# FFN stages: outputs in two PSUM banks for even and odd batches, and the router's products in the bank of the turned x

**Trace summary.** The page is one execution under the profiler, slowest core; times in us unless marked ns, Lnnn a source line. Parts: engine busy times, 40 slices in busy tenths (PEclk is TensorE's granted clock), DMA queues, the critical chain, the costliest instruction groups (busy, mean ns, idle before and its releaser), DMA issues.

```text
span 1643.7 us, 44009 instructions
## 1 busy us (share of the span) xinstructions
PE 1519.1 (92%) x16999; PEld 915.6 (56%) x16999; DVE 1212.3 (74%) x4155; ACT 894.6 (54%) x1452; POOL 360.7 (22%) x532
## 2 busy tenths in 40 slices
PE   2898999999999997899998999999999997999999
PEld 0344444444444443566665577777777765666665
DVE  1988998989988996577777466666666655787775
ACT  1376776767777765444343355555555552444442
POOL 3244454444444433100001000000000001100000
PEclk9799999999999999999999999999999997999999
DMA  4645445454444331222222100000000001332332
GB/s 80 117 69 91 86 68 67 65 70 66 72 64 66 63 60 28 52 54 75 68 62 52 27 3 3 3 3 4 3 3 3 3 3 27 77 86 69 99 82 77
DMA packets 80461, 85.11 MB, mean 52 GB/s; under 512 B 12188, under 2 KB 62332, under 8 KB 80252
## 3 DMA queue, kind: packets, MB, share of 16 engines
q1 hardware_dynamic: 77780, 80.62, 25.7%
q10 hardware_dynamic: 2472, 1.67, 0.6%
HBM read 5.87 MB, written 4.19 MB: 6 GB/s over the span
## 4 chain that ended last, share of the span: by engine, by line
PE 71%; DVE 11%; DMA 5%; issue 4%; ACT 4%; SPq 3%; POOL 1%; ACTq 0%; DVEq 0%; POOLq 0%
PE f_ps_out L1210 8%; PE f_ps_gate L1197 7%; PE f_ps_up L1200 7%; PE l_ps_attn L1692 6%; PE ps_pv L765 6%; PE ps_max L701 6%; PE ps_exp L727 4%; PE l_ps_feat L1647 4%; PE l_ps_pv L1715 4%; DVE probs L577 3%; DMA q_stack<-max_rows 3%; DMA k_stack<-parts 2%; PE f_ps_logits L1177 2%; PE l_ps_pv L1741 1%; SPq L388 1%
## 5 line engine op out<-in xcount | busy, mean ns | idle before, releaser
L577 DVE CUSTOM_DVE_ANT_0 probs<-ps_max,mask_neg 128x512 bf16<-128x512 f32 (+3 forms) x1024 | 448.8, 482 | 79.3 <-PE ps_max L701 79.1
L493 ACT ACTIVATE probs<-ps_exp 128x512 f32<-128x512 f32 x640 | 349.3, 602 | 160.6 <-PE ps_exp L727 149.3
L701 PE MATMUL ps_max<-k_stack,q_stack 72*128 72x512 bf16 (+3 forms) x1024 | 256.9, 315 | 31.1 <-DMA k_stack<-parts 16.2
L727 PE MATMUL ps_exp<-q_stack,k_stack 75*128 75x512 bf16 (+3 forms) x1024 | 249.0, 307 | 16.0 <-DMA q_stack<-max_rows 10.6
L1503 DVE TENSOR_TENSOR l_attn<-l_ps_attn,causal 128x1024 f32<-128x1024 f32 x128 | 156.7, 1224 | 138.8 <-PE l_ps_attn L1692 137.2
L1210 PEld LDWEIGHTS f_ps_out<-w_down,f_hidden 128*128 128x128 f32 x1280 | 165.6, 192 | 104.5 <-issue 102.8
L1015 ACT ACTIVATE f_silu<-f_ps_gate 128x512 f32<-128x512 f32 x160 | 95.5, 597 | 184.9 <-PE f_ps_gate L1197 184.4
L1210 PE MATMUL f_ps_out<-w_down,f_hidden 128*128 128x128 f32 x1280 | 170.6, 276 | 19.4 <-DVE x_all L1132 19.4
L701 PEld LDWEIGHTS ps_max<-k_stack,q_stack 72*128 72x128 bf16 x1024 | 81.2, 100 | 181.5 <-DVE row_max L577 106.0
L1119 DVE TENSOR_TENSOR f_hidden<-f_ps_up,f_silu 128x512 f32<-128x512 f32 x160 | 110.1, 688 | 88.2 <-PE f_ps_up L1200 60.1
L449 POOL TENSOR_SCALAR_AFFINE_SELECT probs<-probs 128x768 f32<-128x768 f32 x128 | 110.6, 864 | 287.8 <-ACT probs L493 287.8
(11 more groups left out here) (153 smaller groups left out, 2178.7 us busy)
## 6 DMA issues: line engine op xcount, KB each, us to landing
f_coef_all<-f_coef_rows SPq DMA_DIRECT2D x256, 128.0 KB, 2.4
q_stack<-parts SPq DMA_DIRECT2D x288, 64.0 KB
k_stack<-parts SPq DMA_DIRECT2D x279, 64.0 KB
out_x<-x_all SPq DMA_DIRECT2D x3, 1024.0 KB, 5.4
x_all<-in_L_attn_a_x SPq DMA_DIRECT2D x3, 256.0 KB, 10.9
q_stack<-max_rows ACTq DMA_DIRECT2D x32, 24.0 KB
k_stack<-parts ACTq DMA_DIRECT2D x9, 64.0 KB
out_x<-x_all SPq DMA_DIRECT2D x1, 512.0 KB, 3.6
```

The costliest lines, as they stand in the source:

```text
L493: act.activation(dst, src, ACT.Exp, scale=SCALE).then_inc(exp_done, 1)
L577: return dve.tensor_tensor_reduce(summed_rows((PP * p + n) % 3)[:, col:col + w], bank[:, col:col + w], g.mask_neg[:, T - w:T], 1.0, LOWEST ...
L701: return pe.matmul(bank[:, col:col + 128 * (j + 1)], qs[0:ROWS, hl, 128 * j:128 * j + 128], ks[0:ROWS, hl, 0:128 * (j + 1)], start=True, s ...
L727: return pe.matmul(bank[:, col:col + T - 128 * j], ks[0:MROWS, hl, 128 * j:128 * j + 128], qs[0:MROWS, hl, 128 * j:T], start=True, stop=True)
```

**Old kernel.**

- median of 3 runs: 1642.25 us (1640.33 to 1647.6)
- the profiled execution: 1645.42 us, span 1643.7 us
- TensorE (PE) busy: 1519.1 us, 92%
- VectorE (DVE) busy: 1212.3 us, 74%
- ScalarE (ACT) busy: 894.6 us, 54%
- chain that ended last: PE 71%, DVE 11%, DMA 5%, issue 4%, ACT 4%
- in it: output products, line 1210: 8%
- in it: gate and up products, lines 1197 and 1200: 7% and 7%

**Computes.**

```
x = x + softmax_attention(layernorm(x), W, b)                 # 16 heads of 8, causal
x = x + ffn(layernorm(x), ...)
x = x + linear_attention(layernorm(x), Wqkv, bqkv, Wout, bout, proj)
x = x + ffn(layernorm(x), ...)

def ffn(x, ...):
    shared = down_s(silu(x @ gate_s) * (x @ up_s))            # 128 wide
    probs = softmax(x @ router)                               # 8 experts
    coef = probs where among the top 2, else 0
    expert_out[e] = down_e(silu(x @ gate_e) * (x @ up_e))     # 64 wide each
    return sum_e coef[e] * expert_out[e] + shared
```

**Change tried.** The output bank becomes two, used by even and odd batches, and the logits move into the bank of the turned x, which keeps the count at eight. The down products of a batch now wait for the addition to x of the batch before the last. Turning the next x waits for the shifted logits of the batch before. Around the second FFN's start the logits and their shifts of the first two batches are moved earlier (from step NU - 1 to the end of NU - 2, and from NU + 1 to NU), and what uses `ps_build` after them waits for the shift.

```diff
@@ -916,7 +916,8 @@
 
         bank = {name: ps("ps_" + name, [128, T]) for name in banks}
         ps_gate, ps_up = [bank["gate0"], bank["gate1"]], [bank["up0"], bank["up1"]]
-        ps_out, ps_turn, ps_logits, ps_coef = bank["out"], bank["turn"], bank["logits"], bank["coef"]
+
+        ps_out, ps_turn, ps_logits, ps_coef = [bank["out0"], bank["out1"]], bank["turn"], bank["turn"], bank["coef"]
 
         out_stored = sem("out_stored")
         stats_done = sem("stats_done")
@@ -1129,7 +1130,7 @@
         def add_to_x(dve, e):
             dve.wait_ge(down_done, CH * (e + 1))
             tile = g.x_all[:, e]
-            dve.tensor_tensor(tile, tile, ps_out[:, :].rearrange("p (j c) -> p j c", j=TILES), ALU.add)\
+            dve.tensor_tensor(tile, tile, ps_out[e % 2][:, :].rearrange("p (j c) -> p j c", j=TILES), ALU.add)\
                 .then_inc(x_added, 1)
 
         FIRST_HALF = 5
@@ -1165,14 +1166,13 @@
             pe.wait_ge(xn_done, e + 1)
             if e:
                 pe.wait_ge(xn_t_done, e)
+                pe.wait_ge(shifted_done, e)
             for j in range(TILES):
                 last = pe.transpose(ps_turn[:, 128 * j:128 * j + 128], xn[:, j, :], g.ident[:, :])
             last.then_inc(xn_turned, 1)
 
         def logits(pe, e):
             pe.wait_ge(xn_t_done, e + 1)
-            if e:
-                pe.wait_ge(shifted_done, e)
             for j in range(TILES):
                 last = pe.matmul(ps_logits[:, E * j:E * j + E], xn_t[:, e % 3, 128 * j:128 * j + 128],
                                  g.w_router[:, :], start=True, stop=True)
@@ -1204,10 +1204,10 @@
                 pe.wait_ge(gated_done, CH * (e + 1))
             else:
                 pe.wait_ge(weighted, PR * e + n + 1)
-            if n == 0 and e:
-                pe.wait_ge(x_added, e)
+            if n == 0 and e >= 2:
+                pe.wait_ge(x_added, e - 1)
             for j in range(TILES):
-                last = pe.matmul(ps_out[:, 128 * j:128 * j + 128], hidden[:, n, 128 * j:128 * j + 128],
+                last = pe.matmul(ps_out[e % 2][:, 128 * j:128 * j + 128], hidden[:, n, 128 * j:128 * j + 128],
                                  g.w_down[:, n, :], start=(n == 0 and j == 0), stop=(n == CH - 1),
                                  skip_group_check=True)
             last.then_inc(down_done, 1)
@@ -1220,7 +1220,7 @@
                     if n < 2 and e:
                         down(pe, e - 1, n + 3)
                     if n >= 2 and e < NB:
-                        if (e, n) == (0, 2):
+                        if (e, n) == (1, 2):
                             f.out_free(pe)
                         down(pe, e, n - 2)
                     if n == 0 and e + 2 < NB:
@@ -1571,8 +1571,6 @@
                     normalise(i, v)
 
                 b = batch(i, s + 1)
-                if s == NU - 1:
-                    g.ffn3.shift_logits(dve, 0)
                 if b:
                     v_out(dve, i, b)
                 if u is not None:
@@ -1585,14 +1583,15 @@
                     g.ffn3.clear(dve)
                     g.ffn3.norm(dve, 0)
                 if s == NU - 2:
+                    g.ffn3.shift_logits(dve, 0)
                     g.ffn3.norm(dve, 1)
                 if s == NU - 1:
                     for k in range(g.ffn3.ROUTE):
                         g.ffn3.route_step(dve, 0, k)
                 if s == NU:
+                    g.ffn3.shift_logits(dve, 1)
                     g.ffn3.norm(dve, 2)
                 if s == NU + 1:
-                    g.ffn3.shift_logits(dve, 1)
                     for k in range(5):
                         g.ffn3.route_step(dve, 1, k)
 
@@ -1650,7 +1649,7 @@
 
         def prepare_on_tensor(pe, e, n):
             if (e, n) == (NB - 2, 1):
-                pe.wait_ge(before.xn_t_done, NB)
+                pe.wait_ge(before.shifted_done, NB)
                 turn_normed(pe, 0, 0)
             if (e, n) == (NB - 2, 2):
                 q_project(pe, 0, 0)
@@ -1659,7 +1658,7 @@
             if (e, n) == (NB - 2, 4):
                 v_project(pe, 0, 0)
             if (e, n) == (NB - 1, 3):
-                pe.wait_ge(before.shifted_done, NB)
+                pe.wait_ge(before.x_added, NB - 1)
                 pe.wait_ge(before.coef_rows_done, NB)
                 pe.wait_ge(g.proj_padded, GROUP)
                 pe.wait_ge(k_full_done, 1)
@@ -1771,7 +1770,7 @@
                     pe.wait_ge(v_aug_done, min(v_read, 2 * NB) if isinstance(i, int) else v_read)
                     pe.wait_ge(biased, upto(i, 2, o))
                     if o >= NB - 2:
-                        pe.wait_ge(g.ffn3.xn_t_done, o - NB + 3)
+                        pe.wait_ge(g.ffn3.shifted_done, o - NB + 3)
                     for j in range(TILES):
                         last = pe.transpose(ps_build[:, 128 * j:128 * j + 128], y_norm[:, o % 2, j, :],
                                             g.ident[:, :])
@@ -1796,9 +1795,6 @@
                 if v is not None:
                     within(i, v)
                     history(i, v)
-                if s == NU - 1:
-                    pe.wait_ge(feat_out, 2 * KINDS * NU)
-                    g.ffn3.logits(pe, 0)
 
                 if u is not None:
                     score_pair(i, u, 2)
@@ -1822,7 +1818,11 @@
                     sums(i, u)
                 if n is not None:
                     features(i, n, TOKENS)
-                if s == NU + 1:
+                if s == NU - 2:
+                    g.ffn3.logits(pe, 0)
+                if s == NU - 1:
+                    pe.wait_ge(feat_out, 2 * KINDS * NU)
+                if s == NU:
                     g.ffn3.logits(pe, 1)
 
             run(pe, step)
@@ -1882,8 +1882,8 @@
                 over.enter_context(nc.sbuf_tensor("ffn_memory", [128, FFN_BYTES // 4], F32))
                 big = (over.enter_context(nc.sbuf_tensor("f_silu", [128, 2, T], F32)),
                        over.enter_context(nc.sbuf_tensor("f_hidden", [128, 5, T], F32)))
-            g.ffn1 = emit_ffn(nc, g, 1, ("turn", "logits", "coef", "gate1", "gate0", "up0", "up1", "out"), big)
-            g.ffn3 = emit_ffn(nc, g, 3, ("turn", "logits", "coef", "gate0", "gate1", "up0", "up1", "out"), big, out=out)
+            g.ffn1 = emit_ffn(nc, g, 1, ("turn", "out0", "coef", "gate1", "gate0", "up0", "up1", "out1"), big)
+            g.ffn3 = emit_ffn(nc, g, 3, ("turn", "out0", "coef", "gate0", "gate1", "up0", "up1", "out1"), big, out=out)
             third.enter_context(nc.sbuf_tensor("ffn_memory_again", [128, FFN_BYTES // 4], F32))
             g.linear = emit_linear_attention(nc, g, values)
```

**Effect.** Change in run time: -1.3%.

| | before | changed |
|---|---|---|
| median | 1641.29 us (1638.69 to 1647.6, 4 runs) | 1621.53 us (1618.52 to 1624.68, 4 runs) |
| ratio | | 0.9874, 95% interval 0.985 to 0.9899 |
| profiled execution | 1645.42 us, span 1643.7 | 1624.68 us, span 1622.9 |
| TensorE busy | 1519.1 us, 92% | 1516.8 us, 93% |

The kernel is 1.3% faster, about 20 us. TensorE does the same work in a shorter span. The page of the changed kernel shows it at the output products: under 5, busy and mean ns of one, then the idle time before them; under 4, shares of the chain of waits.

A forecast was written before the change was run, and what follows sets the result against it. TensorE was taken as the bound in both FFN stages. Minus 24 us for the waits plus 2.5 us lost at the end of linear attention gave about 21.5 us less: 1620 us, range 1613 to 1630.

The forecast's parts named there:

- Size of the gain: First output product of a batch in both FFN stages: 24 waits vanish at 0.9 to 1.1 us each, 22 to 26 us.
- Nothing new opens: Steady FFN batch: turning the next x, some 7 us after the shift, costs nothing; VectorE's and ScalarE's work moves forward too.
- The preparation of the second FFN: End of linear attention: logits formed earlier delay VectorE's second norm; 2 to 3 us lost in all.
- a norm that starts some 3 us later: End of linear attention: VectorE's second norm must first wait for logits that TensorE forms after the token features.
- about 1 us that comes back: End of linear attention: about 1 us of logits taken out of the next step, set against the later norm.
- the second pair of logits: Near the end of the stage: a similar reordering adds about 0.5 us more loss at most.
- The slower outcome: Turn waits on the shift in every batch, 1.5 us more than the addition costs, 24 batches: about 1655 us; slower 0.02.

**Why the prediction was right.**

**The main cause.** The change saves 12.7 us in each FFN stage because TensorE no longer waits, once in each of 12 of the 16 batches, for VectorE to empty the only output bank. With just that wait put back in the changed kernel, its two banks kept, the FFN stages took 224.83 and 244.53 us against 224.91 and 244.59 before and 212.20 and 231.82 changed, and the whole 1644.76 us, 1.0021 (0.9997 to 1.0045) of the kernel before. Ahead of the addition stood 1.3 us of layernorm statistics in VectorE's queue (769.83 to 771.14 in one batch): with the addition to x put before them, and nothing else changed, the one-bank kernel took 1616.77 us, 0.9861 (0.9813 to 0.9909) of before, with none of the 24 waits left. The 12 batches of a stage that waited are also the 12 whose addition had statistics in front.

**Size of the gain: right.** The prediction took 24 waits at 0.9 to 1.1 us, 22 to 26 us in all, more than the 0.81 us of idleness that the trace shows for each (19.4 over 24), because the held products began 1.80 us after the up products. Each wait was worth 12.71 / 12 = 1.06 us, 25.5 us in all. In the usual batch it was 1.01 us (15.83 less 14.82): 0.94 us are the later start (1.80 less the 0.86 us of an unheld batch), and the held products then also took 0.97 us to the next ones instead of 0.89. Three of the 24 batches lasted 15.96 to 16.17 us, which is most of what is left up to 1.06; why they did was not looked into. The idle column alone would have given 19.4 us, a quarter too little, mostly because a matmul's recorded end runs past the start of the next (1.02 us are recorded for up products that are followed after 0.86).

**Nothing new opens: right.** The prediction held that turning the next x into the bank it shares with the logits waits for nothing in a steady batch, with about 7 us to spare. TensorE's timeline through a batch of the changed kernel has no idle time, the next turn comes 7.2 us after the shift, and the batch takes 14.82 us, as long as in the kernel with the addition put first, where turn and logits have banks of their own.

**The preparation of the second FFN: right in kind, too high in size.** The prediction named a norm that starts some 3 us later because VectorE first waits for logits, about 1 us that comes back as the logits leave a later step, and up to 0.5 us of loss from the second pair of logits, near the end of the stage: 2 to 3 us lost. The delay is shown, at 2.5 us. VectorE waits 2.11 us there, TensorE's wait behind it is 4.04 us and was 2.51, and the way from the turn of the first x to the products held by that wait is 15.67 us and was 13.15; with the same logits put back to their old step it was 13.15 again. The 1 us is shown too: from the products that read the state to the next scores it took 1.75 us with the logits in between and 0.76 without. The term whose sign missed is that of the second pair. Formed earlier, it fills time in which TensorE used to wait for the last normalised output, and makes the turn of that output wait 0.60 us for the shift; from the state products ahead of it to the first gate product it took 13.58 us before and 13.78 with the addition put first, against 13.39 changed, 13.51 with the wait put back and 13.10 with the first logits put back. So it gains a little, 0.2 us between before and changed. The three terms give 2.52 - 0.99 - 0.19 = 1.3 us of loss. The whole stretch grew by 1.53 us, but that agreement is luck, since TensorE's clock, which the prediction left out, moved it by about 1 us each way: the products behind the longer wait took 6.42 us at granted clocks of 0.50 to 0.55, where they had taken 5.24 at 0.66 to 0.68, and the coefficients and the turn behind a later wait took 0.97 us at 0.92, where they had taken 1.76 at 0.50.

**What the sum did not hold.** About 2.4 us in the softmax stage and 0.7 us between the FFN stages went the other way in the profiled executions. The first is within the scatter: two kernels with the same instructions in that stage reached the first output product at 679.07 and 670.68 us. The second is in these two executions TensorE's clock after the 7.20 us wait for the last coefficients, which accounts for 0.95 us, below; over all five kernels this stretch took 443.90 to 445.66 us. The predicted 1620 us and the measured 1621.53 us are closer than either justifies. The slower outcome that the prediction named, about 1655 us if the turn waited for the shift, did not arise; the 1655 us are 1.5 us in each of 24 batches less the 24 us saved, where its words, 1.5 us on top of what the addition cost, would give some 24 us more.

**Bank or queue.** The Trainium skill, "Perfetto Trace Analysis", section "Optimization Strategy", says that the same gap repeating on the engine that should be saturated can mean that there is too little SBUF or PSUM for the next tile; its section "Matmuls" says to rotate independent groups through different banks. By that rule the bank is what is missing, and the trace agrees that a second one ends the 24 gaps. But the kernel with the addition put first ends the same 24 gaps with one bank. Here the bank was held too long by the order of a queue, and either remedy was enough.

**What to carry to other kernels.**

A gap that repeats on the bounding engine can be worth more than its idle time in the trace (here 1.06 us against 0.81): take the distance from start to start, held against unheld, times the number of times. Before a second buffer is bought for it, look at what stands ahead of the freeing instruction in the other engine's queue; here 1.3 us of work that nobody was waiting for had gone first, and swapping two calls gained as much as a second bank. A buffer that is paid for by sharing another one costs nothing in the steady loop if the slack is there (7.2 us here), and may be paid where the loop is entered (2.5 us at one place here, of which 1 us came back in the next step).

**What the runs showed of the hardware.**

TensorE's clock after a pause is not the same from one execution to the next. After the wait of 7.20 us for the last coefficients, before and changed both go on at the low level (1.2 GHz, a granted clock of 0.50), but the clock rises at different times.

```profile
901.54 1.11 PE L1186 MATMUL f_ps_coef<-ident,f_coef 128*128 128x128 f32 x4 [7.20 <-DVE f_coef L1109]
```

```profile
891.27 1.11 PE L1186 MATMUL f_ps_coef<-ident,f_coef 128*128 128x128 f32 x4 [7.20 <-DVE f_coef L1110]
```

Stretches of the timeline with the granted clock (the third number from the end), first before, then changed, cut at the same distances from the end of the wait (to within 0.03 us):

```profile
901.50:905.00 3.50, 3.46 (x10) 2.44 (x11) 1.88 (x3) 1.09 (x2) 0.00 (x0) 0.50 0.00 0
905.00:908.00 3.00, 3.00 (x14) 1.97 (x13) 1.38 (x2) 0.60 (x1) 0.00 (x0) 0.93 0.57 146
```

```profile
891.20:894.70 3.50, 3.43 (x10) 2.43 (x11) 1.90 (x4) 1.08 (x2) 0.00 (x0) 0.50 0.00 0
894.70:897.70 3.00, 3.00 (x12) 1.92 (x11) 0.92 (x2) 0.60 (x1) 0.00 (x0) 0.60 0.56 145
```

The same instructions took 6.29 us from those coefficients to the second gate products behind them before, 7.24 changed, 6.22 with the wait put back, 6.08 with the first logits put back and 6.06 with the addition first. In the kernel with the first logits put back, a wait of 2.66 us was followed by a stretch at a granted clock of 0.59, where the changed kernel waited 1.41 us and went on at 1.00. Nor does the length of the wait decide it. One of 2.51 us before was followed by 5.24 us at a granted clock of 0.66 to 0.68; the same instructions behind the same wait, 2.50 us, took 3.69 us at 1.00 with the addition first:

```profile
1348.90 0.90 PE L1692 MATMUL l_ps_attn<-l_query_feat,l_key_feat 64*64 64x128 f32 x32 [2.50 <-DVE l_attn L1503]
1349.73 1.16 PE L1789 MATMUL l_ps_build<-weights_t,l_y_t 128*128 128x128 f32 x8
1350.82 1.95 PE L1715 MATMUL l_ps_pv<-l_attn,l_v_aug 128*32 128x128 f32 x64
```

Around a wait of a few microseconds such a comparison of two single executions is good to about 1 to 1.5 us, no better.

The Trainium skill, "TensorE: Matmul & The Clock Gate", section "What's actually happening", says of a kernel's start that the time at which the clock rises depends on when the first matmul falls and varies from run to run. Read across to the end of a wait, as an inference, the 0.95 us between 7.24 and 6.29 is chance and no cost of the change; that the kernels with the wait put back and with the first logits put back, which have the same instructions there as the changed one, took 6.22 and 6.08 us agrees.
